# Attention A: the first four heads' maxima reach the score product by transposes and matmuls, and GpSimd compares the weights in eleven pieces

**Profiler page.** One profiled execution on the slowest core, in us unless ns is written; L12 is line 12 of the kernel. 1 busy time (PEld: TensorE's weight loads), 2 busy tenths in 40 slices (PEclk: granted clock), 3 DMA queues, 4 the chain that ended last, 5 costly groups with the idle time before them and its releaser, 6 DMA issues.

```text
span 300.1 us, 4770 instructions; the slowest of 8 cores (296.7 to 300.1 us)
## 1 busy us (share of the span) xinstructions
PE 256.0 (85%) x1623; PEld 214.4 (71%) x1623; DVE 214.3 (71%) x504; ACT 155.2 (52%) x315; POOL 139.8 (47%) x132
## 2 busy tenths in 40 slices
PE   7699653999987799689899797998969989898895
PEld 5468422766655588579799696798967989897784
DVE  7957890867835859865778958869787696857544
ACT  9643201555763144225776458267582676846242
POOL 9810296000000209772868479293892938361300
PEclk9979655799999999799999799799997999999998
DMA  6968994000004301420001303004030000000001
GB/s 165 237 219 120 122 129 55 2 4 3 3 1 148 133 0 24 151 109 0 1 2 22 137 0 122 3 0 159 0 123 2 0 3 0 0 2 0 0 3 35
DMA packets 7767, 16.83 MB, mean 56 GB/s; under 512 B 1280, under 2 KB 3840, under 8 KB 7744
## 3 DMA queue, kind: packets, MB, share of 16 engines
q1 hardware_dynamic: 6960, 15.42, 19.6%
q10 hardware_dynamic: 784, 1.11, 2.9%
HBM read 13.06 MB, written 0.26 MB: 44 GB/s over the span
## 4 chain that ended last, share of the span: by engine, by line
PE 37%; DVE 25%; issue 10%; DMA 9%; POOL 8%; ACT 8%; ACTq 0%; DVEq 0%; POOLq 0%; SPq 0%
PE psum L1453 8%; PE psum L1108 6%; DMA qs<-mT 5%; PE psum L1304 4%; DMA ffn_raw<-in_w 4%; PE psum L1479 3%; DVE attn L932 3%; DVE kst L939 3%; PE psum L1208 3%; PE psum L1225 2%; ACT qs L490 2%; PE psum L1188 2%; POOL ninv L447 2%; DVE big_lo L890 2%; POOL kvinv L443 2%
## 5 line engine op out<-in xcount | busy, mean ns | idle before, releaser
L803 DVE CUSTOM_DVE_ANT_0 xn<-psum,maskrow 128x512 f32<-128x512 f32 (+1 forms) x64 | 27.4, 487 | 12.8 <-PE psum L1188 12.3
L634 ACT ACTIVATE relu<-psum,bias,scale 128x256 f32<-128x256 f32 x64 | 31.9, 569 | 6.5 <-PE psum L1440 4.8
L404 POOL TENSOR_TENSOR w_lo<-w_raw,w_hi 128x512 fp32r<-128x512 f32 (+1 forms) x24 | 29.3, 1233 | 11.8 <-DVE w_hi L872 11.8
L567 ACT ACTIVATE U<-psum 128x512 f32<-128x512 f32 (+1 forms) x48 | 22.0, 530 | 23.3 <-PE psum L1213 23.3
L1453 PE MATMUL psum<-attn,vsb 128*128 128x256 f32 x128 | 33.6, 410 | 0.0
L932 DVE TENSOR_TENSOR attn<-relu 128x512 f32<-128x512 f32 x32 | 27.6, 868 | 4.1 <-ACT relu L634 4.1
L1453 PEld LDWEIGHTS psum<-attn,vsb 128*128 128x128 f32 x128 | 25.8, 212 | 3.4
L439 POOL TENSOR_TENSOR kvinv<-kvss,expo 128x8 f32<-128x8 f32 x8 | 13.1, 1636 | 29.4 <-DVE kvss L979 29.4
L353 POOL TENSOR_TENSOR varied<-mv,eps 128x2 f32<-128x2 f32 (+1 forms) x8 | 1.7, 212 | 53.6 <-DVE mv L736 53.5
L1208 PE MATMUL psum<-qs,ks 128*128 128x512 f32 (+1 forms) x64 | 18.3, 386 | 6.8 <-DMA qs<-mT 6.7
L1188 PE MATMUL psum<-ks,qs 128*128 128x512 f32 (+1 forms) x64 | 20.3, 445 | 2.7 <-DMA ks<-U 2.1
(11 more groups left out here) (207 smaller groups left out, 781.1 us busy)
## 6 DMA issues: line engine op xcount, KB each, us to landing
w_raw<-in_wb SPq DMA_DIRECT2D x8, 896.0 KB, 4.9
ffn_raw<-in_w SPq DMA_DIRECT2D x3, 768.0 KB, 10.8
qs<-U SPq DMA_DIRECT2D x12, 128.0 KB, 9.7
ks<-U ACTq DMA_DIRECT2D x8, 128.0 KB, 9.6
qw_raw<-in_wq SPq DMA_DIRECT2D x4, 256.0 KB, 5.3
U<-in_wqk SPq DMA_DIRECT2D x2, 384.0 KB, 6.3
xres<-in_x SPq DMA_DIRECT2D x2, 256.0 KB, 3.2
ks<-U SPq DMA_DIRECT2D x4, 128.0 KB, 12.5
```

Source lines behind the costliest of these rows:

```text
L404: pool.tensor_tensor(w_lo[p % 2][:, at], w_raw[p % 2][:, at], w_hi[p % 2][:, at].bitcast(F32), ALU.subtract).then_inc(w_lo_set, 1)
L567: act.activation(PT[:, k % 2, g, 512 * j:512 * j + n], bank[P2_BANKS[j][0]][:, 0:n], ACT.Exp, scale=float(DH) ** -0.5).then_inc(p2_exp, 1)
L634: act.activation(relu[hh][:, j, :], bank[SIM_BANKS[j // 2]][:, (j % 2) * OWN:(j % 2 + 1) * OWN], ACT.Relu, bias=bias[p % 2][:, j, hh:hh + ...
L803: last = dve.tensor_tensor_reduce(masked[:, (3 * n + j) % 2, c:c + w], bank[to][:, c:c + w], maskrow[:, S - w:S], 1.0, -3.0e38, ALU.add, A ...
```

**Timings so far.**

| | before |
|---|---|
| time, median of 3 | 301.22 us |
| the profiled execution's own span, slowest core (7) | 300.1 us |
| spans of the 8 cores | 296.7 to 300.1 us |
| TensorE busy | 256.0 us (85%) |
| VectorE busy | 214.3 us (71%) |
| ScalarE busy | 155.2 us (52%) |
| GpSimd busy | 139.8 us (47%) |
| first DMA of the maxima (`qs<-mT`), issue to landing | 40.47 to 49.9 us: 9.40 us |
| the same DMA for later pairs | 1.90 to 1.96 us |
| first subtraction that splits the maxima (L814) | 2.68 us; later ones 0.17 to 0.26 us |

**Computes.**

```python
x = x + attn_a(layernorm(x))     # 16 heads of 16, half of them rotated by position, causal softmax
x = x + ffn(layernorm(x), w1, w2, w3)
x = x + attn_b(layernorm(x))     # 16 heads, relu(..)**2 of normalised q and k, gates
x = x + ffn(layernorm(x), w1, w2, w3)

# attn_a, the part that matters here
scores = einsum('bhqd,bhkd->bhqk', q, k) * scale
scores = where(causal, scores, finfo.min)
out = einsum('bhqk,bhkd->bhqd', softmax(scores), v) @ Wo.T

# ffn: weights are quantised to -1, 0, 1
quantize = lambda w: clip(round(w / (mean(abs(w)) + 1e-8)), -1, 1)
```

**Patch.** For the first four heads (two pairs, `DIRECT` = 2) `m2` is transposed in four pieces, one for each tile of 128 queries, so that the parts of the maxima lie as rows of 512 in four partitions. ScalarE copies them to `mrow`, one for each pair. The second pass adds them with one more matmul for each of its four score products, with `msel` (a 4 x 128 selector for each head of the pair, set once by GpSimd) as weights. These heads need no DMA of the maxima; their two extra rows of `qs` are left as they were set at the start, at zero. The other twelve heads are unchanged. GpSimd's three comparisons are cut into four, four and three pieces (384 columns, 384 columns, 512 columns), and VectorE waits for all the pieces of a weight.

```diff
@@ -36,6 +36,7 @@
 PIECE = 2
 KROWS = 3 * DH
 PIECES = H // PIECE
+DIRECT = GH // PIECE
 MASKED = -1e30
 
 
@@ -98,6 +99,8 @@
         m2 = sb("m2", [P, MROWS * PIECE * TB], F32R)
         mT = sb("mT", [MROWS * PIECE * TB, P])
         rden = sb("rden", [P, TB, GH])
+        mrow = [sb(f"mrow{q}", [MROWS * PIECE, S], F32R) for q in range(DIRECT)]
+        msel = sb("msel", [MROWS * PIECE, PIECE, P], F32R)
 
 
         region = ExitStack()
@@ -185,8 +188,8 @@
         (pj_mm, pj_t, pj_rot, pj_hi, pj_lo, v_mm, v_out, vg_pad, ks_ones) = (sem(n) for n in (
             "pj_mm", "pj_t", "pj_rot", "pj_hi", "pj_lo", "v_mm", "v_out", "vg_pad", "ks_ones"))
         stack_in = [sem(f"stack_in{g}") for g in range(NG)]
-        (p1_mm, p1_red, m_split, m_tr, m_copied) = (sem(n) for n in (
-            "p1_mm", "p1_red", "m_split", "m_tr", "m_copied"))
+        (p1_mm, p1_red, m_split, m_tr, m_copied, msel_set) = (sem(n) for n in (
+            "p1_mm", "p1_red", "m_split", "m_tr", "m_copied", "msel_set"))
         m_in = [sem(f"m_in{q}") for q in range(PIECES)]
         wb_in = [sem(f"wb_in{i}") for i in range(2)]
         (p2_mm, p2_exp, pv_mm, ot_copied, ot_tr, den_inv, att_set, at_tr, at_hi, at_lo, oa_mm, x_a) = (sem(n) for n in (
@@ -221,6 +224,8 @@
         PJ_BANKS = ((2, 3), (4, 5), (6, 7), (0, 1))
         STEPS = NG * GH
         LAG = 4
+        HALVED = [(slice(None), k, slice(c, c + FP // 2)) for k in range(KD) for c in (0, FP // 2)]
+        BELOW = (HALVED, HALVED, [(slice(None), slice(f, f + 2)) for f in range(0, NF, 2)])
         STACKED = 6 * 16
 
         PLAIN, SWAPPED = 0, 1
@@ -371,6 +376,11 @@
             pool.tensor_tensor(woa_lo[:, :, :].rearrange("p k c -> p (k c)"), woa_raw,
                                woa_hi[:, :, :].rearrange("p k c -> p (k c)").bitcast(F32), ALU.subtract).then_inc(wa_lo, 1)
 
+            pool.wait_ge(ident_in, 16)
+            pool.tensor_tensor(msel[:, :, :], ident[0:MROWS * PIECE, 0:PIECE].rearrange("p (h o) -> p h o", o=1).broadcast_to([MROWS * PIECE, PIECE, P]),
+                               ident[0:MROWS * PIECE, PIECE:2 * PIECE].rearrange("p (h o) -> p h o", o=1).broadcast_to([MROWS * PIECE, PIECE, P]),
+                               ALU.add).then_inc(msel_set, 1)
+
             def thresholds():
                 pool.wait_ge(tot_out, 1)
                 pool.tensor_scalar(thr[:, 0, :], total[:, :], 1.0 / (FF * DM), Q_EPS, ALU.mult, ALU.add).then_inc(thr_set, 1)
@@ -380,7 +390,9 @@
                 pool.wait_ge(thr_set, 3)
 
             def below(w):
-                pool.tensor_scalar(quantized[w], raw[w], thr[:, 2, w:w + 1], None, ALU.is_lt).then_inc(below_set, 1)
+
+                for piece in BELOW[w]:
+                    pool.tensor_scalar(quantized[w][piece], raw[w][piece], thr[:, 2, w:w + 1], None, ALU.is_lt).then_inc(below_set, 1)
 
             thresholds()
             for w in range(3):
@@ -538,7 +550,10 @@
             def max_out(q):
                 k, g = divmod(PIECE * q, GH)
                 act.wait_ge(m_tr, q + 1)
-                if q >= 1:
+                if q < DIRECT:
+                    act.activation(mrow[q][:, :], bank[TR_BANK][0:MROWS * PIECE, :], ACT.Copy).then_inc(m_copied, 1)
+                    return
+                if q > DIRECT:
                     act.wait_ge(m_in[q - 1], 16)
                 act.activation(mT[:, :], bank[TR_BANK][0:MROWS * PIECE * TB, 0:P], ACT.Copy).then_inc(m_copied, 1)
                 act.wait_ge(m_copied, q + 1)
@@ -785,7 +800,7 @@
                 dve.tensor_tensor(parts[:, g, 1].bitcast(F32R), rot[:, g % 2, 1], parts[:, g, 0], ALU.subtract).then_inc(pj_lo, 1)
 
             def ternary(w):
-                dve.wait_ge(below_set, w + 1)
+                dve.wait_ge(below_set, sum(len(pieces) for pieces in BELOW[:w + 1]))
                 dve.scalar_tensor_tensor(quantized[w], raw[w], thr[:, 1, w:w + 1], quantized[w].bitcast(F32),
                                          ALU.is_gt, ALU.subtract).then_inc(wq_set, 1)
 
@@ -1193,9 +1208,14 @@
             def scores2(u):
 
                 k, g = divmod(u, GH)
+                q = u // PIECE
                 if u % PIECE == 0:
-                    pe.wait_ge(m_in[u // PIECE], 16)
+                    if q < DIRECT:
+                        pe.wait_ge(m_copied, q + 1)
+                    else:
+                        pe.wait_ge(m_in[q], 16)
                     if u == 0:
+                        pe.wait_ge(msel_set, 1)
                         pe.wait_ge(bf_const, 2)
                         pe.wait_ge(v_out, 2)
                         pe.wait_ge(pj_t, 2 * NG)
@@ -1207,6 +1227,9 @@
                         w = S - jt * P
                         pe.matmul(to[:, c:c + w], ks[:, k, g, jt * P:(jt + 1) * P], qs[:, k, g, jt * P:S],
                                   start=(c == 0), stop=False, skip_group_check=True)
+                        if q < DIRECT:
+                            pe.matmul(to[:, c:c + w], msel[:, u % PIECE, :], mrow[q][:, jt * P:S],
+                                      start=False, stop=False, skip_group_check=True)
                         c += w
                     n = len(jts)
                     diagonals = to[:, 0:P] if n == 1 else to.rearrange("p (b c) -> p b c", c=P)[:, 0:4:3, :]
@@ -1236,6 +1259,12 @@
                     pe.wait_ge(m_copied, q)
                 if q >= 5:
                     pe.wait_ge(att_set, 1 if q < 7 else 2)
+                if q < DIRECT:
+                    by_tile = m2[:, :].bitcast(F32).rearrange("p (a t) -> p t a", t=TB)
+                    for t in range(TB):
+                        last = pe.transpose(bank[TR_BANK][0:MROWS * PIECE, t * P:(t + 1) * P], by_tile[:, t, :], ident)
+                    last.then_inc(m_tr, 1)
+                    return
                 pe.transpose(bank[TR_BANK][0:MROWS * PIECE * TB, 0:P], m2[:, :].bitcast(F32), ident).then_inc(m_tr, 1)
 
             def transpose_values(k):
```

**Estimate beforehand.** TensorE's order was taken to set the pace in attention A, 36 to 60 us. 5.75 + 1.3 - 4.0 - 0.4 = 2.7 us, plus about 0.7 hidden, gave 3.4 us saved: 297.8 us, range 295.3 to 300.2.

**Outcome.** Change in run time: +2.4%.

The changed kernel took 309.26 us (median of 4; 308.46 to 309.97) against 301.6 us before: ratio 1.0235, 95% interval 1.0202 to 1.0269. It is slower. A ratio leaves disturbed executions out, so it is to be read rather than the quotient of two medians.

What follows compares the result with a forecast made beforehand.

Steps and rivals of the forecast that it cites:

- The wait for the maxima's DMA would go: Attention A, first head's second pass: TensorE's 5.75 us idle until the maxima's DMA landed at 49.91 goes.
- the row copy on ScalarE was off the path: Attention A: ScalarE's row copy, like GpSimd's extra pieces, is off the path; no time counted for it.
- VectorE's first subtraction would shrink: Attention A, maxima: VectorE's 2.68 us beside GpSimd's first comparison shrinks to about 0.5 us; 1.3 us counted.
- the 2.1 us that I had weighed with 60%: Attention A: all heads after the first subtraction come about 2.1 us earlier; counted at 60%, 1.3 us.
- The added products at 0.7 or 1.3 us a head: Attention A, first four heads: four more matmuls, 1,280 columns per head, cost 1.3 us in the slow part, 0.7 fast.
- 4.0 less 0.7: Attention A: added products cost 4.0 us, two heads at each price, less about 0.7 us hidden in waits for exponentials.
- Six more transposes for 0.4 us: Attention A: six more transposes add 0.4 us.
- The cold stretch keeps its length: Attention A: the half-clock stretch moves earlier and keeps its length, so two heads are priced slow and two fast.
- The way to a slower time: Clock half through four heads, products cost 5.2 us, pieces save nothing, full-clock work slows: 302.5 us; chance of slower 0.05.
- 3.4: Attention A ends 3.4 us earlier: 2.7 us plus about 0.7 us for the hidden part; what follows moves with it.

**Why the prediction was wrong.**

It said 297.8 us, faster; the kernel took 309.26 us, 2.35% longer than before (interval 2.02 to 2.69%).

**The main cause.** The added matmuls contract over only 4 rows. Alternating with products of the whole array, they did not overlap with their neighbours as products of 128 rows do, and in the profiled execution four of the eight cores stood at half clock for most of the four heads that have them. With the same columns in the same order, but zero-filled to 128 rows, the kernel took 298.09 us and was faster than the kernel before by 1.2% (ratio 0.9883, interval 0.9846 to 0.9919). Added to the kernel before with nothing else changed, and contributing only zeros, 4-row products took it from 302.7 to 318.71 us, with the half clock lasting to between 74 and 78 us on all eight cores, and 128-row ones to 305.68 us, with the half clock ending between 52 and 56.5 us. The loss doesn't grow with the number of missing rows: 64 rows took 317.80 us, nearly as much as 4, and 68 rows 305.30 us.

**The wait for the maxima's DMA would go: right.** TensorE had stood idle for 5.75 us until 49.91 us. In the changed kernel the second pass starts at 41.40 us, with no idle time before it, so the row copy on ScalarE was off the path, as forecast.

**VectorE's first subtraction would shrink: right, and worth its full amount once the DMA wait was gone.** It fell from 2.68 us to 0.21. I counted 1.3 us for it. In the kernel before, the pieces alone changed nothing (ratio 1.0011, 0.9966 to 1.0057), since the wait for the DMA grew from 5.75 to 7.96 us. With the maxima on the new path, taking the pieces away cost about 5 us (315.29 against 309.26 us; ratios 1.0411 and 1.0235 to the kernel before, with intervals that don't touch, and 1.76% of 302 us is 5.3 us). Only 2.2 us of this lie in attention A on the core that ends it last (108.02 against 105.78 us), close to the 2.1 us that I had weighed with 60%; the rest came later in the kernel, where the slowest core without the pieces had a clock of 0.81 from 250 to 300 us, and isn't shown to be the pieces' doing. The other cores gained more from the pieces: without them all eight cores were at half clock to 68.5 us or longer, with them four, to between 62 and 69.5 us. With the pieces four cores had full clock before the first added product, without them none. That TensorE's pause behind the slow subtraction decides this (2.41 us without the pieces) fits, but was not tested by itself.

**The added products at 0.7 or 1.3 us a head: this step failed.** I priced a 4-row product by its columns, from the rows of whole-array products. At half clock a head takes 5.76 us in the changed kernel (48.46 to 54.22 us), against 2.96 us before (53.15 to 56.11 us): 2.8 us for the added products, not 1.3. At full clock a head with 4 rows takes 3.47 us (47.40 to 50.87 us), one with 128 rows 2.24 us (44.88 to 47.12 us) and one of the kernel before 1.70 us (56.11 to 57.81 us): 1.8 us for 4-row products, not 0.7. For products of 128 rows the price was about right: in the kernel before they cost 2.8 us for four heads, where I had 4.0 less 0.7.

**Six more transposes for 0.4 us: too low.** The four transposes of a pair of heads hold TensorE for about 0.7 us at half clock (37.32 to 38.02 and 45.87 to 46.59 us) where the single one held it for 0.08 us (51.75 to 51.83 us), so the two pairs cost 1.3 us.

**The cold stretch keeps its length: this step failed, and it cost most.** Before, the clock came back about 6 us after the work had started again, on the slowest core (49.91 to 56 us). In the changed kernel TensorE is shown as busy from 38 us without a gap, and still has half its clock to 69.5 us on the slowest core; on two other cores it even fell back from full to half, at 41.5 and 43 us, amid these products. From the first head's second pass to that of the fifth the slowest core took 23.89 us (41.40 to 65.29), a core of the same execution that had full clock throughout took 14.16 us (40.13 to 54.29), and the kernel with 128 rows 9.87 us (41.77 to 51.64, its first head still in part at half clock). So of the 14.0 us between the first and the last, roughly 9.7 us go with the clock and 4.3 us with the missing overlap. The two cores with full clock from 38.5 us on had spans of 295.3 and 296.2 us, the slowest one of 306.5 us, and that one sets the time.

The two gains brought the start forward by 8.5 us (49.91 to 41.40), the four heads lost 13.7 us (23.89 against 10.21, which is 49.91 to 60.12), and about 1.7 us more went in what follows while the clock was still at half: 6.9 us, by which attention A ends later (105.78 against 98.87 us). All that comes behind it takes the same time as before.

**The way to a slower time was named, but its size was wrong.** I gave 302.5 us for a clock that stays at half through all four heads. It stayed so on two of the eight cores, and for the greater part on two more. The added products' price was still that of products that overlap (5.2 us), and only about 1.4 us of the 302.5 were left for the heads' own work at half clock: 301.22 us less the 5.75 won, plus 5.2 and 0.4, is 301.1.

**A sum that was near by luck.** 298.09 us with 128 rows is close to the 297.8 us forecast, but not by the forecast's steps. There attention A ended 8.6 us earlier (90.22 against 98.87 us), not 3.4, and two cores that ran from 200 us on at a clock of about 0.8 gave most of the rest back. Without them the longest span in that execution would be 292.2 us instead of 295.8.

**What stays open.** In these traces the busy time doesn't tell the clock: TensorE was shown busy for 10.00 of 10.00 us in a stretch with 28 matmuls at 0.50, and in another with 84 at 1.00. Why the clock stays at half beside 4-row or 64-row products isn't shown: their missing overlap and their fitting into a part of the array came and went together. The Trainium skill, page "TensorE: Matmul & The Clock Gate", section "What's actually happening", says that the array's default is the throttled clock and that activity releases it. The kernel before agrees: half clock while TensorE waited until 49.91 us, full clock from 56 us, after it had worked again.

**What to carry to other kernels.**

Price a small-contraction matmul by a measured row of its own kind, never by its columns alone; where it alternates with products of the whole array, try filling it with zeros to 68 rows or more, which adds no columns (317.80 us with 64 rows against 305.30 with 68 here; nothing between the two was measured). When work is moved out of a wait into a stretch at half clock, forecast for the core on which the clock stays low, because the slowest of eight sets the time, and compare the number of matmuls in a window, not the busy share. Two parts of a change can be worth nothing apart and much together: the pieces gave nothing while a DMA wait lay behind them, and at least 2.2 us without it.

**What the runs showed of the hardware that was not expected.**

- A product of 4 or 64 rows between products of 128 rows loads its weights 0.72 us after the start of the product ahead of it, one of 68 or 128 rows 0.17 us after (each behind 512 columns at half clock).
- The granted clock can stay at 0.50 for over 30 us (35.5 to 69.5 us on one core) while TensorE is shown as busy nearly throughout, and can fall from 1.00 to 0.50 in the midst of such work.
- A VectorE subtraction of 128x8 elements took 2.68 to 2.95 us beside GpSimd's comparison of 1,536 columns, and 0.17 to 0.21 us beside pieces of 384.
- In the kernel with 128-row products two cores of a die ran from 250 to 287 us at a granted clock of 0.81, the other six at 0.98 to 1.00. The Trainium skill, page "TensorE: Matmul & The Clock Gate", section "Seeing it yourself", tells of a limiter that takes a whole die to 13/16 of the clock; the ratio agrees (0.81), but here two cores of the die kept nearly full clock, so the measurement differs from it in whom it takes.
